# One bias vector of a graph layer: loaded as a single row and added by a one-row matmul, instead of loaded into 128 partitions and added by VectorE

**Profiler page.** One profiled execution on the slowest core, in us unless ns is written; L12 is line 12 of the kernel. 1 busy time (PEld: TensorE's weight loads), 2 busy tenths in 40 slices (PEclk: granted clock), 3 DMA queues, 4 the chain that ended last, 5 costly groups with the idle time before them and its releaser, 6 DMA issues.

```text
span 116.1 us, 1838 instructions; the slowest of 8 cores (114.9 to 116.1 us)
## 1 busy us (share of the span) xinstructions
PE 107.1 (92%) x636; PEld 93.3 (80%) x636; DVE 89.9 (77%) x258; ACT 78.8 (68%) x178; POOL 10.7 (9%) x19
## 2 busy tenths in 40 slices
PE   5975999999999999999999999999999999995780
PEld 2416698869888778889999889999998999984670
DVE  0199894499989997899998988987999839606671
ACT  0228469988898385797938687486736659999800
POOL 3033330000000000000000000000001603400300
PEclk9999999999999999999999999999999999999859
DMA  2880895000000000000000000000000000000074
GB/s 69 229 208 20 193 265 176 6 0 0 0 3 0 0 0 6 0 0 0 0 0 0 0 6 0 0 3 6 0 0 0 0 0 0 0 8 0 12 218 132
DMA packets 5337, 4.52 MB, mean 39 GB/s; under 512 B 336, under 2 KB 4816, under 8 KB 5328
## 3 DMA queue, kind: packets, MB, share of 16 engines
q1 hardware_dynamic: 4896, 3.93, 12.4%
q10 hardware_dynamic: 432, 0.48, 1.5%
HBM read 3.36 MB, written 1.05 MB: 38 GB/s over the span
## 4 chain that ended last, share of the span: by engine, by line
PE 80%; ACT 11%; DVE 4%; POOL 1%; issue 1%; DVEq 0%; ACTq 0%; POOLq 0%
PE ps_a L481 6%; PE ps_a L482 6%; PE ps_a L492 6%; PE ps_b L481 5%; PE ps_b L482 5%; PE ps_b L492 5%; PE ps_b L506 4%; PE ps_b L542 3%; PE ps_b L419 3%; PE ps_b L514 3%; PE ps_a L961 3%; PE ps_a L419 3%; PE ps_b L507 3%; PE ps_a L506 3%; PE ps_a L514 3%; PE ps_a L507 3%
## 5 line engine op out<-in xcount | busy, mean ns | idle before, releaser
L618 ACT ACTIVATE gates_a<-ps_a,bias 128x256 f32<-128x256 f32 (+2 forms) x39 | 19.6, 565 | 7.7 <-PE ps_a L514 6.6
L618 ACT ACTIVATE gates_b<-ps_b,bias 128x256 f32<-128x256 f32 (+2 forms) x39 | 19.4, 564 | 5.1 <-PE ps_b L514 4.6
L481 PE MATMUL ps_b<-h_hi_b,W_hi 128*128 128x256 f32 (+2 forms) x39 | 12.9, 343 | 0.0
L481 PE MATMUL ps_a<-h_hi_a,W_hi 128*128 128x256 f32 (+2 forms) x39 | 12.6, 336 | 0.0
L482 PE MATMUL ps_a<-h_hi_a,W_lo 128*128 128x256 f32 (+2 forms) x39 | 12.4, 329 | 0.0
L482 PE MATMUL ps_b<-h_hi_b,W_lo 128*128 128x256 f32 (+2 forms) x39 | 12.3, 327 | 0.0
L896 POOL TENSOR_TENSOR rstd_b<-var_b,neg_half 128x4 f32<-128x4 f32 x4 | 4.4, 1094 | 79.4 <-DVE var_b L697 79.4
L492 PE MATMUL ps_b<-h_lo_b,W_hi 128*128 128x256 f32 (+2 forms) x39 | 9.1, 329 | 0.0
L492 PE MATMUL ps_a<-h_lo_a,W_hi 128*128 128x256 f32 (+2 forms) x39 | 9.1, 329 | 0.0
L481 PEld LDWEIGHTS ps_b<-h_hi_b,W_hi 128*128 128x128 f32 x39 | 7.4, 189 | 0.8 <-issue 0.2
L506 PE MATMUL ps_b<-t_hi_b,W_hi 128*128 128x256 f32 (+2 forms) x24 | 7.7, 328 | 0.3 <-DVE t_hi_b L807 0.3
(11 more groups left out here) (160 smaller groups left out, 263.7 us busy)
## 6 DMA issues: line engine op xcount, KB each, us to landing
x_b<-in_x SPq DMA_DIRECT2D x4, 128.0 KB, 3.7
x_a<-in_x SPq DMA_DIRECT2D x4, 128.0 KB, 4.7
xc_a<-in_lstm SPq DMA_DIRECT2D x1, 512.0 KB, 4.7
hT_a<-in_lstm SPq DMA_DIRECT2D x1, 512.0 KB, 6.3
xo_a<-in_lstm SPq DMA_DIRECT2D x1, 512.0 KB, 7.3
out_x<-xo_b SPq DMA_DIRECT2D x2, 192.0 KB, 2.4
out_x<-xo_a SPq DMA_DIRECT2D x2, 192.0 KB, 2.1
xo_b<-in_lstm SPq DMA_DIRECT2D x1, 256.0 KB, 2.9
```

What stands on the lines that cost most here:

```text
L481: mm(ps, W_hi[:, p - 1, 0, c], x_hi, start=True, stop=False)
L618: nc.scalar.activation(S.gate[scratch(k)][:, gate, 0:w], S.ps[b.bank][:, 0:w], ACT.Tanh, bias=bias[:, c:c + 1], scale=gate_scale(p, gate)) ...
```

**Old kernel.**

| | before |
|---|---|
| time, median of 3 runs | 119.71 us (118.36 to 119.81) |
| the profiled execution's own time | 117.86 us |
| its span on the slowest core | 116.1 us (the 8 cores: 114.9 to 116.1) |
| TensorE matmul (PE) busy | 107.1 us, 92% of the span |
| VectorE (DVE) busy | 89.9 us, 77% |
| ScalarE (ACT) busy | 78.8 us, 68% |
| GpSimd (POOL) busy | 10.7 us, 9% |
| share of the chain that ended last | PE 80%, ACT 11%, DVE 4%, POOL 1% |

**Reference program.**

```python
h = jax.nn.relu(jnp.einsum('ts,bsh->bth', adj, x @ Wg0 + bg0))   # x: relu(layernorm(x))
h = jax.nn.relu(jnp.einsum('ts,bsh->bth', adj, h @ Wg1 + bg1))
for p in range(1, MAX_SKIP + 1):        # LSTMs over windows of p rows, gates from h
    ...
# then a second layernorm and a graph attention layer
```

**Patch.**

`bg1` is loaded as one row into one partition, in place of a load that repeats it in all 128 partitions. GpSimd fills one more row, with -1.0, and `FILLS`, which TensorE waits for before its first product, goes from 5 to 6. TensorE adds the product of the row of -1.0 and the row `bg1` into the same PSUM tile, so that it holds `neg_B @ Wg1 - bg1`; VectorE copies it with its sign turned. The wait for the load moves from VectorE to TensorE.

```diff
-        bg1_bc = sb("bg1_bc", [P, P])
+        bg1_row = sb("bg1_row", [1, P])
+        minus_one = sb("minus_one", [1, P])
...
-        FILLS = 5
+        FILLS = 6
...
             elif kind == "bias" and k == 1:
                 pe.wait_ge(neg_B_ready, 1)
-                mm(A.ps[1][:, 0:P], neg_B[:, :], Wg1_sb, start=True, stop=True).then_inc(prep_mm, 1)
+                pe.wait_ge(bg1_in, 16)
+                mm(A.ps[1][:, 0:P], neg_B[:, :], Wg1_sb, start=True, stop=False)
+                mm(A.ps[1][:, 0:P], minus_one[:, :], bg1_row[:, :], start=False, stop=True).then_inc(prep_mm, 1)
...
             elif kind == "bias" and k == 1:
-                dve.wait_ge(bg1_in, 16)
                 dve.wait_ge(prep_mm, 2)
-                nc.vector.tensor_tensor(M_bias[:, :], bg1_bc[:, :], A.ps[1][:, 0:P], ALU.subtract)\
+                nc.vector.tensor_scalar(M_bias[:, :], A.ps[1][:, 0:P], -1.0, None, ALU.mult)\
                     .then_inc(M_bias_ready, 1)
...
             pool.memset(ones[:, :], 1.0).then_inc(fills, 1)
             pool.memset(neg_half[:, :], -0.5).then_inc(fills, 1)
+            pool.memset(minus_one[:, :], -1.0).then_inc(fills, 1)
             pool.memset(ident[:, :], 0.0).then_inc(fills, 1)
...
             act.dma_start(late_sb[:, :], late).then_inc(late_in, 16)
-            act.dma_start(bg1_bc[:, :], bg1.unsqueeze(0).to_broadcast([P, P])).then_inc(bg1_in, 16)
+            act.dma_start(bg1_row[:, :], bg1).then_inc(bg1_in, 16)
...
-        "bg1": get("L0_gnn_bg1"),
+        "bg1": get("L0_gnn_bg1").reshape(1, P),
```

**Estimate beforehand.** TensorE's order was taken to set the pace where the change acts. Fill 0.10 plus one-row product 0.22 gave +0.3 us on about 119.5 us: predicted 119.7 us, range 118.4 to 120.6 us.

**After the run.** Slower: a run takes 0.84% more time than it did.

| | before | after |
|---|---|---|
| time, median of 16 runs each | 118.53 us | 119.28 us |
| ratio, with its 95% interval | | 1.0084 (1.0056 to 1.0113) |
| slowest core's span in the profiled execution | 116.1 us | 117.6 us (cores: 115.5 to 117.6) |
| that execution's own time | 117.86 us | 119.43 us |

The change made the kernel slower by 0.8%, outside the noise. The direction was the forecast one, but the forecast was +0.3 us (a quarter of a per cent), less than half of the +0.75 us between the medians. Ratios, and the medians over cores further down, leave out runs over 1.5% above the fastest of their kernel (here 4 of the 16 before) or with one die over 1% longer than the other, while the times in us are medians of all runs: 119.28 / 118.53 is 1.0063.

What follows compares the result with a forecast made beforehand.

Steps and rivals of the forecast that it cites:

- the second term of the sum: On TensorE's chain after the bias product: the added one-row product, priced by its columns, adds 0.22 us.
- The fill: On the chain ahead of the warm-ups: one more fill of 128 columns adds 0.1 us, passed on to neg_B.
- the smaller load frees nothing that anyone waits for: Load of bg1: the 64 KB landed near 11.0 us, nearly 4 us before VectorE used it at 14.81 us.
- the wait moved to TensorE costs nothing: TensorE's wait for the bg1 row: it should land before 13.89 us, so waiting there costs nothing.
- The strongest way to the other side: Start of kernel: without the 64 KB, inputs and weights land earlier, outweighing the product, about 118.9 us; no separate chance given.
- VectorE's copy: Copy into M_bias on VectorE: with one input it may take 0.05 us less than 0.27 us; no one waits.
- part of the delay to be swallowed: After the added work: later waits may swallow part of the +0.3 us; no size given.

**Why the prediction was right in direction and too small.**

**Main cause.** The changed kernel is slower because the one-row product sits in TensorE's gapless order between products of 128 rows and costs 0.61 us there, not 0.22 us (the first adjacency products of stream A, which stand behind it on the path, start 0.74 us later, 16.75 us against 16.01 us, and 0.13 us of that is the added fill): 0.41 us for itself, and 0.19 us more on the eight products behind it (1.98 against 1.79 us), which makes 0.60 us by these rounded rows. With the same product made at full height, 128 rows of -1/128, it took 0.22 us and the eight behind it 1.79 us, and an undisturbed core (mean granted clock 0.99 or more) came to 115.6 us in place of 115.9 us. With the one-row product made twice, the second took 0.22 us. What costs is each change of height: the next weight load then starts about 0.2 us later than it otherwise would. The Trainium skill has this in "TensorEngine Tiling (Array Packing)", section Key Properties: "Changing tiling mode (not just tile) drains the TensorE". The weight loads here agree with that (0.43 and 0.41 us apart, against 0.22 and 0.23 us at equal height), though no trace names the mode, so that this is the reason is not shown.

**The step that failed** is the second term of the sum, 0.22 us for the one-row product, taken from its number of columns: "It has as many columns as the products of L419" (the adjacency products of 128 rows, eight of which take 1.79 us). Columns do set the time of a product in a row of its like, and that is also what the Trainium skill states in "TensorE: Matmul & The Clock Gate", section "Why this matters for your kernels", that a single product over 32 rows takes the time of one over 128; the second of two one-row products took 0.22 us in agreement, while a lone one took 0.41 us. But the price of 0.22 us was read off products whose neighbours have the same shape, and was applied to one whose neighbours do not. The term measured about 0.6 us.

**The fill** was taken as 0.1 us and measured 0.13 us; moved behind everything that TensorE's first product waits for, it gave back 0.14 us (16.75 to 16.61 us). That step held.

**Nothing off the chain pays for it.** The prediction said that the smaller load frees nothing that anyone waits for, and that the wait moved to TensorE costs nothing. Both held: with 64 KB loaded and the one-row product kept, the first products of stream A started at 16.74 us, against 16.75 us with 0.5 KB, and with the same wait on TensorE ahead of a product of full height nothing was added but that product's 0.22 us. The strongest way to the other side, an earlier start by the lighter traffic, did not happen: the first normalised product starts at 10.01 us in the changed kernel and 9.87 us before, later by the fill. VectorE's copy was forecast 0.05 us shorter and took the same 0.27 us, which no one waits for.

**Later waits swallow little.** The prediction allowed for part of the delay to be swallowed. In an undisturbed core the delay of 0.74 us at 16 us is about 0.6 us in the span (115.3 to 115.9 us). The slowest core's median moved from 116.85 to 117.5 us, by 0.65 us, and the times by 119.28 - 118.53 = 0.75 us. The path accounts for that: 0.74 us is 0.6% of 118.53 us, as much as the medians of the times differ by (1.0063), and inside the interval of 0.56% to 1.13%.

**What the clock adds is not settled to a tenth.** Stretches at 1.2 GHz lengthen the slowest core of both kernels by about the same: 116.85 - 115.3 = 1.55 us before, 117.5 - 115.9 = 1.6 us after. That they cancel is read from the spans. Over all the runs on record, though, the two kinds of kernel differ. In 17 of 53 runs of the kernel before (one more, of 126.15 us, had cores at 0.833), in 5 of 10 of it with the fill alone and in 4 of 12 with the added product at full height, some core had a mean clock of 0.968 or less and a span of 117.6 us or more; the traced cores of this kind have two low stretches. In none of the 58 runs of the changed kernel and its four variants that keep the one-row product was a core below 0.976. Why is not shown.

This moves the ratios: such runs of the kernel before took 119.46 us or more, the others 118.6 us in the median. Among the 16 times of the kernel before beside the changed kernel two are as long (119.71 and 119.81 us), among the 35 beside the variant with the wide load 13. The changed kernel stood at 1.0084, and this variant, whose chain agrees with it to 0.01 us and whose time is 119.37 us against 119.28 us, at 1.0025. What of the 1.0084 goes beyond the path's 0.6% can be this scatter.

The predicted 119.7 us lies close to 119.28 us partly by accident: it started from about 119.5 us for the kernel before, whose median over 16 runs is 118.53 us.

**What to carry to other kernels.**

Price a small product by its neighbours too: one with fewer rows than those around it cost almost three times its columns' worth here, 0.22 us for itself and about 0.4 us for the two changes of height. Where TensorE sets the pace and another engine has slack, an addition that VectorE did at no cost in the same instruction is not worth moving to it; if it must move, give the product the height of its neighbours, or put all products of the small height side by side. An instruction that is off every busy engine, like a fill on GpSimd, is still on the path when the first product waits for it.

**What the runs showed of the hardware.**

- A change from 128 rows to 1 and back held back the next weight load by about 0.2 us each way; between two products of one row there was no such delay (0.22 us).
- A fill of one partition by 128 numbers took as long in GpSimd's chain as one of 128 partitions by 128: 0.13 and 0.14 us.
- On one core of the changed kernel's traced execution, 2.00 us in which TensorE was idle, up to 10.0 us, were followed by about 3.4 us at the lower of the two levels (mean granted clock 0.57 from 10 to 12 us and 0.58 from 12 to 14 us), at a cost of about 1.5 us (18.22 us against 16.75 us at the first products of stream A, on two cores of that execution). The seven others were idle for 1.84 to 2.68 us at that place and kept the full clock there, so the length of the idle time does not decide it alone. One more warm-up product, of about 0.85 us, in that gap removed the stretch, by the mean clocks of the cores (none of 80 below 0.98, against 15 of 120), and left an undisturbed core's span as it was. The Trainium skill, "TensorE: Matmul & The Clock Gate", section "What's actually happening", says of the window over which the clock gate watches TensorE that "it doesn't reset when your kernel starts"; that cores of one execution differ, with the same work at nearly the same time, agrees.
